# One attention and FFN block on one core: the prologue in four steps, and head 0 in another order

**Profile.** How to read it: one execution, slowest core, us unless ns; L and a number is a source line. 1 busy time by engine, 2 the same in 40 slices (tenths; PEclk the granted TensorE clock), 3 DMA queues, 4 the chain that set the end, 5 groups by cost and what they waited for, 6 DMA issues and landing times.

```text
span 519.6 us, 12006 instructions
## 1 busy us (share of the span) xinstructions
PE 509.6 (98%) x3351; PEld 466.9 (90%) x3351; DVE 433.8 (83%) x1060; ACT 377.6 (73%) x890; POOL 349.4 (67%) x495
## 2 busy tenths in 40 slices
PE   8998999999999999999999999999999999999996
PEld 3987898999999899999999999899999989999886
DVE  5688789888888988888798888988888888888975
ACT  3678677697867769686786868778786776968653
POOL 5687885866858488683868848586685838758301
PEclk9999999999999999999999999999999999999999
DMA  5200101000010100001010010101001000000002
GB/s 157 72 2 8 35 1 42 3 27 15 2 41 0 40 0 19 21 0 40 0 40 0 0 40 0 40 0 40 0 0 40 0 10 0 10 1 2 2 1 81
DMA packets 18614, 10.82 MB, mean 21 GB/s; under 512 B 2208, under 2 KB 18592, under 8 KB 18592
## 3 DMA queue, kind: packets, MB, share of 16 engines
q1 hardware_dynamic: 17600, 10.49, 6.9%
q10 hardware_dynamic: 992, 0.07, 0.1%
HBM read 9.51 MB, written 1.05 MB: 20 GB/s over the span
## 4 chain that ended last, share of the span: by engine, by line
PE 92%; DVE 5%; issue 1%; ACT 1%; POOL 0%; DVEq 0%; POOLq 0%
PE pT_ps L684 12%; PE qkv_ps L592 10%; PE qkv_ps L594 9%; PE qkv_ps L593 9%; PE yT_ps L594 7%; PE yT_ps L592 7%; PE yT_ps L593 7%; PE score_big L592 5%; PE score_big L594 4%; PE score_big L593 4%; PE misc L649 3%; PE score_big L785 2%; PE score_small L594 2%; PE score_small L593 2%; PE score_small L592 2%
## 5 line engine op out<-in xcount | busy, mean ns | idle before, releaser
L983 ACT ACTIVATE stage<-qkv_ps 128x384 f32<-128x384 f32 x116 | 57.2, 493 | 86.6 <-PE qkv_ps L594 86.5
L1286 DVE TENSOR_TENSOR pT_lo<-pT_ps,pT_hi 128x384 fp32r<-128x384 f32 (+2 forms) x192 | 100.5, 551 | 10.6 <-ACT pT_hi L1013 10.5
L1013 ACT ACTIVATE pT_hi<-pT_ps 128x384 fp32r<-128x384 f32 (+2 forms) x192 | 86.7, 486 | 26.5 <-PE pT_ps L684 26.3
L1003 ACT ACTIVATE probs<-probs,neg_max 128x384 f32<-128x384 f32 (+7 forms) x128 | 99.1, 776 | 3.2 <-DVE neg_max L1277 2.5
L684 PE MATMUL pT_ps<-ident,probs 128*128 128x128 f32 x576 | 85.9, 276 | 2.6 <-DVE pT_lo L1286 1.9
L592 PE MATMUL qkv_ps<-w_hi,xT_hi 128*128 128x384 f32 x240 | 87.6, 365 | 0.0
L594 PE MATMUL qkv_ps<-w_hi,xT_lo 128*128 128x384 f32 x240 | 81.0, 337 | 0.0
L593 PE MATMUL qkv_ps<-w_lo,xT_hi 128*128 128x384 f32 x240 | 80.7, 336 | 0.0
L684 PEld LDWEIGHTS pT_ps<-ident,probs 128*128 128x128 f32 x576 | 66.3, 140 | 14.7 <-issue 4.7
L448 POOL TENSOR_TENSOR qk_r<-qk_ms,minus_half 128x4 f32<-128x4 f32 x64 | 65.0, 1016 | 17.0 <-DVE qk_ms L1253 15.5
L592 PE MATMUL yT_ps<-pT_hi,v_hi 128*128 128x256 f32 (+1 forms) x224 | 73.0, 326 | 0.0
(11 more groups left out here) (211 smaller groups left out, 1313.8 us busy)
## 6 DMA issues: line engine op xcount, KB each, us to landing
w_raw<-in_wq SPq DMA_DIRECT2D x16, 128.0 KB, 2.3
w_raw<-in_wk SPq DMA_DIRECT2D x16, 128.0 KB, 2.3
w_raw<-in_wv SPq DMA_DIRECT2D x16, 128.0 KB, 2.3
wp_raw<-in_wproj SPq DMA_DIRECT2D x16, 128.0 KB, 2.1
acc<-in_x SPq DMA_DIRECT2D x4, 256.0 KB, 5.1
out<-acc SPq DMA_DIRECT2D x8, 128.0 KB, 1.8
w<-in_ffn_w ACTq DMA_DIRECT2D x1, 64.0 KB, 5.7
q_col<-in_q_w ACTq DMA_DIRECT2D x1, 0.5 KB, 3.0
```

The lines of the kernel that those rows point to most:

```text
L983: act.activation(stage_of(h, k // 2)[:, k % 2, :], qkv_bank(h, k)[:, 0:3 * D], ACT.Copy).then_inc(qkv_read, 1)
L1003: act.activation(probs[:, s % 2, 0:(i + 1) * P], probs[:, s % 2, 0:(i + 1) * P], ACT.Exp, bias=neg_max[:, par, s:s + 1], scale=-1.0, accum ...
L1013: act.activation(pT_hi[g][:, a:b, r * P:(r + 1) * P], pT_ps[(chunk0(h, s) + k) % 2][:, 0:(b - a) * P].rearrange("p (j t) -> p j t", t=P), ...
L1286: dve.tensor_tensor(pT_lo[g][:, a:b, r * P:(r + 1) * P], pT_ps[(chunk0(h, s) + k) % 2][:, 0:(b - a) * P].rearrange("p (j t) -> p j t", t=P ...
```

**Starting point.**

- time, median of 3: 522.52 us (522.31 to 523.04)
- the profiled execution's own time: 521.69 us
- its span: 519.6 us
- TensorE busy: 509.6 us (98%)
- VectorE busy: 433.8 us (83%)
- ScalarE busy: 377.6 us (73%)
- GpSimd busy: 349.4 us (67%)
- chain that ended last: TensorE 92%, VectorE 5%, issue 1%, ScalarE 1%

**Task.**

```python
xn = layernorm(x)                        # over 256, eps 1e-5
q, k = rmsnorm(xn @ Wq, q_w), rmsnorm(xn @ Wk, k_w)      # per head, over 128, eps 1e-5
v = xn @ Wv
scores = q @ k.T / sqrt(128) - slope[h] * (t - s)        # causal
y = rmsnorm(softmax(scores) @ v, sub_w)
out = x + y @ Wproj + fp8_round(xn / xs) * xs @ (ffn_w * ffn_ws).T
```

**Change tried.** The layernorm, the transposes and the splits of x go in four steps of two row tiles. Two transfers of x come first, then head 0's weights, then the other two of x. Row tiles 0 to 3 are normalised by ScalarE (scale and bias), 4 to 7 by VectorE as before. The low part of head 0's weights is formed in two operations, one for each half of the contraction, and the first projection waits for each half by itself. The unused matmuls become 16 and twice 2, and the ten before the first projection are gone. The squares of q and k are scaled by 1/128 on ScalarE, and a column that holds eps is appended to each group, so that one VectorE reduction gives mean plus eps, where a reduction and a second operation stood. In head 0 each engine's list has another order; those of ScalarE and GpSimd are cut below.

```diff
-        squares = sb("squares", [P, 2, 2 * D])
+        squares = sb("squares", [P, 2, 2, D + 1])
...
-        WARM_UP = 24
+        WARM_UP = 16
         POOL_NORMS = (1, 3)
-        KEEP_WARM = 10
...
+        more_squares = y_sq[:, :, :].rearrange("p a t -> p (a t)")[:, 0:4 * (D + 1)].rearrange("p (t a d) -> p t a d", t=2, a=2)
         def squares_of(h, k):
             if isinstance(h, int) and h == 0 and k % 2:
-                return y_sq[:, 0, :].rearrange("p (t n) -> p t n", t=2)
-            return squares[:, :, :]
+                return more_squares
+            return squares
...
+            load_x(0)
+            load_x(1)
             load_w(0, 0)
+            load_x(2)
+            load_x(3)
             load_w(1, 1)
...
+            pool.memset(squares[:, :, :, D:D + 1], EPS)
+            pool.memset(more_squares[:, :, :, D:D + 1], EPS)
...
-            for n in range(2):
-                at = slice(n * NT // 2, (n + 1) * NT // 2)
-                if n == 1:
-                    pool.wait_ge(w_hi_done, 1)
-                    pool.tensor_tensor(w_lo[:, 0], w_raw[:, 0], w_hi[:, 0].bitcast(f32), ALU.subtract).then_inc(w_split, 1)
+            def root_x(n):
+                at = slice(n * NT // 4, (n + 1) * NT // 4)
                 pool.wait_ge(var_ready, n + 1)
                 pool.tensor_tensor(rstd[:, at], rstd[:, at], minus_half[:, at], ALU.pow).then_inc(rstd_ready, 1)
+            def low_w(kt):
+                pool.wait_ge(w_hi_done, 1)
+                pool.tensor_tensor(w_lo[:, 0, kt], w_raw[:, 0, kt], w_hi[:, 0, kt].bitcast(f32),
+                                   ALU.subtract).then_inc(w_half if kt == 0 else w_split, 1)
...
-            pool.wait_ge(w_split, 1)
+            root_x(0)
+            root_x(1)
+            low_w(0)
+            low_w(1)
+            root_x(2)
+            root_x(3)
...
-                if k == 0:
+                if k == 0 and not (isinstance(h, int) and h == 0):
                     pe.wait_ge(w_split, h + 1)
...
-                    if isinstance(h, int) and h == 0 and k % 4 == 0:
-                        pe.wait_ge(xT_read, KT * (k // 4) + kt + 1)
+                    if isinstance(h, int) and h == 0 and kt == 0 and k % 2 == 0:
+                        pe.wait_ge(xT_read, k // 2 + 1)
+                    if isinstance(h, int) and (h, k) == (0, 0):
+                        pe.wait_ge(w_split if kt else w_half, 1)
...
-            def transpose_x(half):
-                for t in range(4):
-                    pe.wait_ge(xn_ready, 4 * half + t + 1)
+            def transpose_x(n):
+                for t in (2 * n, 2 * n + 1):
+                    pe.wait_ge(xn_ready, t + 1)
                     for kt in range(KT):
-                        last = pe.transpose(xT_bank(half * KT + kt)[:, t * P:(t + 1) * P],
-                                            bias_xn(4 * half + t)[:, kt * P:(kt + 1) * P], ident[:, :])
-                        if t == 3:
-                            last.then_inc(xT_ready, 1)
+                        last = pe.transpose(xT_bank(n)[:, (KT * kt + t % 2) * P:(KT * kt + t % 2 + 1) * P],
+                                            bias_xn(t)[:, kt * P:(kt + 1) * P], ident[:, :])
+                last.then_inc(xT_ready, 1)
+            warm(2)
+            warm(2)
             transpose_x(0)
-            warm(KEEP_WARM)
+            transpose_x(1)
             project(0, 0, 0)
             project(0, 0, 1)
-            transpose_x(1)
             project(0, 0, 2)
+            transpose_x(2)
+            transpose_x(3)
             project(0, 0, 3)
...
             score(0, 0, 0)
+            project(1, 1, 2)
             transpose_qk(0, 0, 3, -1)
-            project(1, 1, 2)
-            project(1, 1, 3)
+            transpose_probs(0, 0)
...
             def first_head():
-                transpose_probs(0, 0)
+                project(1, 1, 3)
+                project(1, 1, 4)
                 score(0, 0, 1)
-                project(1, 1, 4)
+                score(0, 0, 2)
                 project(1, 1, 5)
-                score(0, 0, 2)
+                project(1, 1, 6)
                 score(0, 0, 3)
                 transpose_probs(0, 1)
-                project(1, 1, 6)
+                project(1, 1, 7)
                 score(0, 0, 4)
                 transpose_probs(0, 2)
+                transpose_qk(1, 1, 0, 0)
                 score(0, 0, 5)
                 transpose_probs(0, 3)
-                project(1, 1, 7)
-                transpose_qk(1, 1, 0, 0)
+                score(0, 0, 6)
+                transpose_qk(1, 1, 1, 0)
                 transpose_probs(0, 4)
-                score(0, 0, 6)
                 score(0, 0, 7)
                 transpose_probs(0, 5)
-                transpose_qk(1, 1, 1, 0)
                 transpose_qk(1, 1, 2, 0)
                 attend(0, 0, 0, 0)
                 transpose_probs(0, 6)
                 transpose_qk(1, 1, 3, 0)
                 attend(0, 0, 0, 1)
                 transpose_probs(0, 7)
+                transpose_w8()
                 score(1, 1, 0)
-                transpose_w8()
...
-                act.activation(squares_of(h, k), stage_of(h, k)[:, :, 0:2 * D], ACT.Square).then_inc(qk_squared, 1)
+                act.activation(squares_of(h, k)[:, :, :, 0:D],
+                               stage_of(h, k)[:, :, 0:2 * D].rearrange("p t (a d) -> p t a d", d=D),
+                               ACT.Square, scale=D ** -0.5).then_inc(qk_squared, 1)
...
-            act.wait_ge(w_loaded[0], 48)
-            act.activation(w_hi[:, 0], w_raw[:, 0], ACT.Copy).then_inc(w_hi_done, 1)
+            def round_w():
+                act.wait_ge(w_loaded[0], 48)
+                act.activation(w_hi[:, 0], w_raw[:, 0], ACT.Copy).then_inc(w_hi_done, 1)
+            def normed(n):
+                act.wait_ge(shift_ready, n + 1)
+                for t in (2 * n, 2 * n + 1):
+                    act.activation(bias_xn(t), acc[:, t, :], ACT.Identity, scale=rstd[:, t:t + 1],
+                                   bias=x_shift[:, t:t + 1]).then_inc(xn_ready, 1)
             def round_xT(n):
-                half, kt = n // KT, n % KT
                 act.wait_ge(xT_ready, n + 1)
-                act.activation(xT_hi[:, kt, half * 512:(half + 1) * 512], xT_bank(n),
+                act.activation(xT_hi[:, :, 2 * n * P:(2 * n + 2) * P], xT_bank(n).rearrange("p (k t) -> p k t", k=KT),
                                ACT.Copy).then_inc(xT_hi_done, 1)
+            normed(0)
+            round_w()
+            normed(1)
             round_xT(0)
             round_xT(1)
             act.wait_ge(const_ready, 3)
+            copy_qkv(0, 0)
             make_bias(0, 0)
-            copy_qkv(0, 0)
             copy_qkv(0, 1)
+            copy_qkv(0, 2)
             round_xT(2)
             round_xT(3)
-            copy_qkv(0, 2)
             square_qk(0, 0)
             copy_qkv(0, 3)
+            square_qk(0, 1)
             copy_qkv(0, 4)
-            square_qk(0, 1)
             copy_qkv(0, 5)
             copy_qkv(0, 6)
             square_qk(0, 2)
...
-                dve.tensor_reduce(qk_ms[:, k % 2, :], squares_of(h, k).rearrange("p t (a d) -> p (t a) d", d=D),
-                                  AX.X, ALU.add).then_inc(qk_summed, 1)
-                dve.wait_ge(qk_summed, n + 1)
-                dve.tensor_scalar(qk_ms[:, k % 2, :], qk_ms[:, k % 2, :], 1.0 / D, EPS,
-                                  ALU.mult, ALU.add).then_inc(qk_meansq, 1)
+                if isinstance(h, int) and n < 2:
+                    dve.wait_ge(const_ready, 3)
+                dve.tensor_reduce(qk_ms[:, k % 2, :], squares_of(h, k)[:, :, :, :].rearrange("p t a d -> p (t a) d"),
+                                  AX.X, ALU.add).then_inc(qk_meansq, 1)
...
-            def tiles_of(half):
-                return range(half * NT // 2, (half + 1) * NT // 2)
-            def moments(half):
-                for t in tiles_of(half):
-                    if t % 2 == 0:
-                        dve.wait_ge(x_loaded[t // 2], 16)
+            def tiles_of(n):
+                return range(n * NT // 4, (n + 1) * NT // 4)
+            def moments(n):
+                dve.wait_ge(x_loaded[n], 16)
+                for t in tiles_of(n):
                     last = dve.bn_stats(stats[:, t, :], acc[:, t, :])
-                link(last)
-            def variances(half):
-                for t in tiles_of(half):
+                last.then_inc(stats_ready, 1)
+            def spread(n):
+                dve.wait_ge(stats_ready, n + 1)
+                for t in tiles_of(n):
                     last = dve.bn_aggr(mean_var[:, t, :], stats[:, t, :])
                 link(last)
-                at = slice(tiles_of(half)[0], tiles_of(half)[-1] + 1)
+                at = slice(tiles_of(n)[0], tiles_of(n)[-1] + 1)
                 dve.tensor_scalar(rstd[:, at], mean_var[:, at, 1], EPS, None, ALU.add).then_inc(var_ready, 1)
-            def normed(half):
```

(131 more changed lines are left out.)

**Effect.** About level: a run takes 0.46% less time than it did.

The change takes 520.2 us (median of 6 runs, 518.89 to 520.63), where the kernel before took 522.45 us in the same comparison (6 runs, 522.09 to 523.04): ratio 0.9954, 95% interval 0.9943 to 0.9964, or 2.25 us less. Measured again later it was 520.51 us (10 runs) against 521.95 us (26 runs), 0.9970 (0.9960 to 0.9980).

A forecast was written before the change was run, and what follows sets the result against it. The prediction took TensorE, busy nearly throughout from about 60 us, to bound the later heads, and VectorE to pace head 0. From 522.5 us it took 1.4 for the prologue and 1.4 for head 0: 519.7 us, range 517.0 to 521.9.

The forecast's parts named there:

- The prologue wins 1.4 us: Prologue: with head 0's weights loaded after two x loads, the first projection starts near 11.1 instead of 12.55 us, 1.4 us won.
- Time won before the loop reaches the end undiminished: Whole kernel: TensorE is busy nearly throughout from about 60 us, so time won earlier should reach the end in full.
- the clock as the way to a slower kernel: Before the first projection: without ten warm-up products the clock falls, some eight projections at half speed, about 4 us, 525 us; slower 0.13.
- Head 0 gives 1.4 us: Head 0: VectorE paces masks and splits; less work for it and the new order were credited with 1.4 us.
- The removed operation is worth 0.17 us each: VectorE in head 0: one small operation fewer per pair of tiles, 0.17 us each, eight of them before head 1.
- Later heads gain nothing, since TensorE bounds them: Heads after head 0: no gain expected from the change, because TensorE bounds them.

**Why the prediction was right in its sum and wrong in several of its terms.**

The forecast was 519.7 us, 2.8 us less than before, and 520.2 us was measured, 2.25 us less and inside its range. That the sum came so close is partly luck: an omitted gain, an oversized one and omitted losses nearly cancelled. It had 1.4 us for the prologue, 1.4 us for head 0 and nothing else; the trace of the fastest execution has 1.57 us, 0.6 us, 0.9 us in the later heads and a loss of 0.6 us in the stores at the end.

**The main cause.** One VectorE operation instead of two for the means of squares, done alone, brought 1.06 us (520.89 against 521.95 us). The whole change brought 1.44 us beside the same runs of the kernel before, and 2.25 us in the first comparison. The new prologue alone brought nothing that can be told (0.9995, interval 0.9982 to 1.0007), and with seven unused matmuls in its gaps neither (0.9992, 0.9981 to 1.0003). So about half to three quarters of what was measured is the shorter chain of the means. The earlier first projection is real, but its lead reaches the end only in part; with the seven unused matmuls the whole change brought 2.82 us (519.13 against 521.95 us).

**The prologue wins 1.4 us: right.** The first projection was forecast for 11.1 us and starts at 10.98 us, 1.57 us earlier. Loading head 0's weights before the second half of x did it as described: their rounding starts at 7.89 us instead of 9.74 us, and the low part of x, not of the weights, is now last.

**Time won before the loop reaches the end undiminished: wrong.** In one execution of the change the granted clock stayed at 1.00 until the last matmul, and after head 0 the lead was 2.2 us. In another it stood at 0.50 from about 11.4 to 14.9 us, after idle gaps of 1.04 and 0.77 us, and only 0.7 us were left at the same place. The clock missing in that stretch sums to 0.28 + 0.50 + 0.50 + 0.43 = 1.7 us. With seven unused matmuls put into these gaps the first projection is half a microsecond later and the kernel 1.4 us faster. The Trainium skill, "TensorE: Matmul & The Clock Gate", section "HAM oscillation — how this bites in real kernels", describes idle gaps after which TensorE runs at the lower clock. This trace agrees in that, with a clock of 0.50 behind the gaps; the gaps of that section are longer than the 1.04 and 0.77 us here, and for this kernel the measurement decides. The forecast had named the clock as the way to a slower kernel, at about 4 us; in the traced execution it cost less than half of that. The clock is not the only loss. The prologue alone gained about 0.7 us, half of its lead, even in the eight of its twelve executions whose mean clock leaves no room for such a stretch. Of ten executions of the change, five had a mean clock too high for such a stretch, and were still 0.9 us slower than with the seven matmuls (520.05 against 519.13 us). The stores at the end, which the forecast did not think of, took between 2.8 us and 3.9 us from VectorE's last operation to the end of the traced executions.

**Head 0 gives 1.4 us: oversized.** The forecast took it that less work for VectorE in head 0 becomes time of TensorE. In the two traces of the change with the clock at 1.00 there, one of them with the seven matmuls, head 0 added about 0.6 us to the lead. VectorE lost operations, but the new order left it full, 4.79 and 5.00 of 5 us in two windows. TensorE's waits in head 0 did not shrink: they sum to 3.0 us, 2.6 of them for the low parts of the probabilities, and to 2.5 us before. The new order adds nothing that can be told with the old prologue (0.9978 with order and means, 0.9977 with the means alone). With the new prologue and two operations for a mean it does harm: 524.5 us, against 521.7 us with the old order. With the new prologue and one operation, the old order took 522.01 us, more than the change, but there eight of twelve executions have a mean clock low enough for such a fall, so the order's own share stays open.

**The removed operation is worth 0.17 us each: wrong reading of a row.** That is its usual time. Beside a GpSimd operation on larger tensors it ended only when that one did. The kernel before shows both within 2 us, VectorE's rows first, then GpSimd's (the second of these is two powers):

```profile
22.93 0.69 DVE L1253 TENSOR_SCALAR qk_ms<-qk_ms 128x4 f32<-128x4 f32 x1
24.42 0.17 DVE L1253 TENSOR_SCALAR qk_ms<-qk_ms 128x4 f32<-128x4 f32 x1
```

```profile
22.56 1.04 POOL L255 TENSOR_TENSOR qk_n<-stage,qk_r 128x512 f32<-128x512 f32 x1
23.70 1.98 POOL L448 TENSOR_TENSOR qk_r<-qk_ms,minus_half 128x4 f32<-128x4 f32 x2
```

Beside the scaling of q and k (qk_n) it took 0.69 us and ended 0.02 us after it; beside the power of 128 x 4 elements (qk_r) it kept its 0.17 us. In that kernel 22 of the 64 took 0.21 to 0.69 us, each ending 0.02 to 0.03 us after a GpSimd operation; seven ran while a power of 128 x 4 elements was under way, at their usual time, and none ended inside another GpSimd operation. With the new prologue and order and two operations for a mean, one took 1.62 us beside a GpSimd operation of 1.84 us. The Trainium skill, "SBUF — State Buffer", section "Who interferes with whom", calls the port pair that VectorE and GpSimd share an exclusive lock, held for a whole instruction; these ends agree, and the rows beside the powers do not. In the kernel with the new order and two operations for a mean, TensorE stood idle for 2.51 us behind this delay, where it waits 0.57 us in the change, and after that the clock stood at 0.50 from 40.0 to 43.4 us.

**Later heads gain nothing, since TensorE bounds them: wrong.** From head 1 on they gain 0.9 us in all. In the profile of the kernel before TensorE is busy throughout (length, then the busy time of TensorE, its weight loads, VectorE, ScalarE and GpSimd, the granted clock, DMA share and GB/s):

```profile
65.00:135.00 70.00, 70.00 (x468) 65.31 (x467) 60.49 (x147) 52.32 (x126) 49.58 (x70) 1.00 0.06 17
```

And yet the weight load of the last transpose of q and k came late in fourteen heads, 3.8 us in total, because the chain reduction, second operation, power, scaling ended just too late. TensorE lost 0.84 us by it. The removed operation is in that chain; with it removed alone the waits are gone and the stretch is 0.9 us shorter. In eight of these heads it took its own 0.17 us, and they lost 0.34 us together; in six it was held up by GpSimd to 0.21 to 0.28 us, and they lost 0.50 us. That the busy time of TensorE hides such waits is what the forecast overlooked.

**Open.** The mean clocks tell in how many executions the clock can have fallen, but not where. The prologue alone with the seven matmuls still took 521.72 us; six of its twelve executions took 522 us or more, three of these with a mean clock of 0.998 or more, and no trace of these was seen. Why the stores at the end take longer in some executions is not known.

**What to carry to other kernels.**

Before removing matmuls that only fill a gap, look at the granted clock of several executions, not of one: here a prologue with a lead of 1.3 us brought nothing that can be told by itself, and seven cheap fillers made the whole change 1.4 us faster, though not the prologue alone. A small VectorE operation lasted as long as what GpSimd was doing at that moment, so fold it into a neighbour (here a scale and one extra column) rather than price it by its shortest duration. And where TensorE seems busy throughout, read the waits of its weight loads, which show the chains that are just late.

**What had not been expected of the hardware.**

- A VectorE operation on 128 x 4 elements took 0.17 us as a rule and up to 1.62 us beside GpSimd, then ending 0.02 to 0.03 us after GpSimd's operation.
- The reduction over groups of 129 elements, one of them a constant, took 691 ns, against 686 ns over groups of 128: the appended column costs 5 ns.
- In one execution the clock fell to 0.50 for 3.4 us behind two gaps of 1.04 and 0.77 us with transposes between. In another of the same kernel it did not fall; there the warm-up matmuls had run longer (6.79 instead of 5.79 us) and closed the first gap.
- Issuing the eight stores of the result took 6.16 us in one execution and 7.11 us in another, and the end moved with it.
- GpSimd's power of 128 x 2 elements took 0.71 us in the prologue, of 128 x 4 elements 1.03 us.
